# A language tower on one core: the MLP's norm and residual in two VectorE instructions a piece, weight copies placed among ScalarE's last norms, the last sample in halves, and a shared first down batch

### What does this kernel compute?

```python
x = x + h @ w2.T + b2                      # the MLP's residual
x = _layernorm(x, gamma, beta)             # norm 3
h = h + x                                  # outer residual
xn = _layernorm(h)                         # norm 4, no gamma or beta
scale = sigmoid(clip) * max(abs(xn)) / 127 # one number over all samples
xq = clip(round(xn / scale), -128, 127) * scale
prod = silu(xq @ gate_q.T) * (xq @ up_q.T)
out = h + quantised(prod) @ down_q.T       # again one scale over everything
```

### What was edited?

Six things are changed together.

1. Norm 3 and the outer residual: POOL adds beta to h_all of sample t-2, once attention has read it. DVE makes y2 = (y2 - mean) * gamma as soon as the mean is known, and h_all = y2 * rstd + h_all when rstd is there, one instruction per row block each. POOL's gamma and beta work on h1, DVE's tile addition and L1286 and L1297 are gone, and so is the tile h1.
2. DVE's order in a step: all of norm 3 up to y2 * gamma, then norm 4's statistics, then the low parts with h_all between them. Norm 4's mean * rstd takes two small instructions in place of one. The maxima of samples 13 and 14 are taken in step 19.
3. The last sample in halves: the second row block of its down product goes to another PSUM bank, DVE adds the residual and takes statistics of the first block while the second is multiplied, and in norm 4 DVE does the second block while ACT does the first.
4. ACT's weight copies: the gated and up weights and the load of the Silu table stand in step 18 ahead of that step's norm 4, the row scales behind it, and the down weights behind step 19's norm. PE waits for the down weights after `input_scale`.
5. The first down batch: DVE scales pieces 1 and 3 and ACT pieces 0 and 2; ACT goes on to batch 1 without waiting for DVE's clips of batch 0.
6. The row of output scales (orow) is made behind batch 0's clips.

```diff
-        h1 = [carve("work", [NT, D], F32) for _ in range(2)]
+        room["work"] += 2 * NT * D
         y2 = carve("work", [NT, D], F32)
...
+
+        def down_out(s, u, k):
+
+            return bank1[3][:, 0:D] if s == B - 1 and k == 1 else down_bank[u][:, k * D:(k + 1) * D]
...
                         for c in range(HC):
-                            mm = split_mm(down_bank[u][:, k * D:(k + 1) * D],
+                            mm = split_mm(down_out(s, u, k),
                                           [hid_hl[u][hl][:, c, k * P:(k + 1) * P] for hl in range(2)],
                                           [w2_hl[:, hl, c, :] for hl in range(2)], c == 0, c == HC - 1)
+                        if s == B - 1 and k == 0:
+                            mm.then_inc(sem("down_half"), 1)
                     mm.then_inc(sem("down_mm"), 1)
...
+            pe.wait_ge(sem("down_weights"), 1)
 
...
+                if t == B + 2:
+                    for w, dst in enumerate((wgT, wuT)):
+                        act.wait_ge(sem("wguT_mm"), w + 1)
+                        for c in range(DC):
+                            A(dst[:, c, :], bank2[w][:, 512 * c:512 * c + 384].bitcast(BF16), ACT.Copy)
+                    A(qs[:, 12:13], cols[:, 4:5], ACT.Silu)
                 s = t - 4
                 if live(s, B):
                     after(act, "nmr4", s + 1)
-                    for k in range(NT):
+                    for k in range(NT if s < B - 1 else NT - 1):
                         at = (s * NT + k) * D
                         A(x_all[:, at:at + D], h_all[:, at:at + D], ACT.Identity, scale=rstd[:, 1, k:k + 1],
                           bias=nmr[:, 1, k:k + 1]).then_inc(sem("x3"), 1)
+                if t == B + 2:
+                    act.wait_ge(sem("swd_mm"), 1)
+                    A(swd_r[:, :], bank1[3][:, 0:D], ACT.Copy).then_inc(sem("act_weights"), 1)
+                if t == B + 3:
+                    act.wait_ge(sem("wdT_mm"), 1)
+                    A(wdT[:, 0:3, :].rearrange("p i d -> p (i d)"), bank1[1][:, 0:384].bitcast(BF16), ACT.Copy)
+                    A(wdT[:, 3, :], bank1[1][:, 384:512].bitcast(BF16), ACT.Copy)
+                    A(wdT[:, 4, :], bank1[2][:, 0:128].bitcast(BF16), ACT.Copy)
+                    A(wdT[0:IR, 5, :], bank1[2][0:IR, 128:256].bitcast(BF16), ACT.Copy)
+                    A(wdT[IR:P, 5, :], bank1[2][IR:P, 256:384].bitcast(BF16), ACT.Copy).then_inc(sem("down_weights"), 1)
                 if isinstance(t, int) and t in (6, 8, 10):
                     n = (t - 6) // 2
...
 
             def down_act(t, u):
                 if isinstance(t, int) and t == 0:
-                    for lo in range(0, PW, PIECE):
+                    for lo in range(0, PW, 2 * PIECE):
                         A(pr[0][:, lo:lo + PIECE], work[:, lo:lo + PIECE], ACT.Identity, scale=qs[:, 5:6],
                           bias=cols[:, 6:7]).then_inc(sem("pr"), 1)
                 elif live(t, NB):
-                    after(act, "pq_sub", t - 1 + (PIECES - 1))
+                    if not (isinstance(t, int) and t == 1):
+                        after(act, "pq_sub", t - 1 + (PIECES - 1))
                     after(act, "pq_whole", t - 2)
                     A(pr[u], work[:, ds(t * PW, PW)], ACT.Identity, scale=qs[:, 5:6], bias=cols[:, 6:7]
                       ).then_inc(sem("pr"), 1)
-                    after(act, "pr", t + 1 + (PIECES - 1))
...
                 if isinstance(t, int) and t in (3, 4):
                     after(dve, "x1" if t == 3 else "yn", NT * B)
+
+                def largest_input(s):
+
+                    after(dve, "x3", NT * s + (NT if s < B - 1 else NT - 1))
+                    if s == B - 1:
+                        after(dve, "x3_last", 1)
+                    dve.tensor_reduce(amax[:, ds(s, 1)], x_all[:, slice_of(s)], AX.X, ALU.max,
+                                      apply_absolute_value=True).then_inc(sem("amax"), 1)
...
-                    for k in range(NT):
+                    for k in range(1 if s == B - 1 else 0, NT):
                         ins = dve.bn_stats(stats[:, 0, k, :], y2[:, k, :])
                     ins.then_inc(sem("bn3"), 1)
-                s = t - 4
-                hs = slice_of(s)
-                if live(s, B):
-                    after(dve, "h1_beta", s + 1)
-                    TT(h_all[:, hs], h_all[:, hs], h1[u].rearrange("p k d -> p (k d)"), ALU.add).then_inc(sem("h1"), 1)
-                s = t - 3
-                if live(s, B):
-                    own()
+                    if s == B - 1:
+                        after(dve, "bn3_first", 1)
                     after(dve, "bn3", s + 1)
                     for k in range(NT):
                         ins = dve.bn_aggr(mv[:, 0, k, :], stats[:, 0, k, :])
                     ins.then_inc(sem("ag3"), 1)
+                    after(dve, "ag3", s + 1)
+                    TS(veps[:, 0, :], mv[:, 0, :, 1], EPS_LN, None, ALU.add).then_inc(sem("veps3"), 1)
+                    for k in range(NT):
+                        ins = STT(out=y2[:, k, :], in0=y2[:, k, :], scalar=mv[:, 0, k, 0:1], in1=gamma_r[:, :],
+                                  op0=ALU.subtract, op1=ALU.mult)
+                    ins.then_inc(sem("y2_gamma"), 1)
                 s = t - 4
                 if live(s, B):
-                    own()
                     after(dve, "h1", s + 1)
                     for k in range(NT):
                         ins = dve.bn_stats(stats[:, 1, k, :], h_all[:, ds(s * (NT * D) + k * D, D)])
                     ins.then_inc(sem("bn4"), 1)
-                s = t - 3
-                if live(s, B):
-                    after(dve, "ag3", s + 1)
-                    TS(veps[:, 0, :], mv[:, 0, :, 1], EPS_LN, None, ALU.add).then_inc(sem("veps3"), 1)
-                s = t - 4
-                if live(s, B):
-                    own()
                     after(dve, "bn4", s + 1)
-                    after(dve, "x3", NT * s)
                     for k in range(NT):
                         ins = dve.bn_aggr(mv[:, 1, k, :], stats[:, 1, k, :])
                     ins.then_inc(sem("ag4"), 1)
                     after(dve, "ag4", s + 1)
                     TS(veps[:, 1, :], mv[:, 1, :, 1], EPS_LN, None, ALU.add).then_inc(sem("veps4"), 1)
+                if t == B + 3:
+                    largest_input(B - 3)
+                    largest_input(B - 2)
                 s = t - 1
                 if live(s, B) and part in (ALL, "up"):
                     hidden_low(s, 0)
                 s = t - 3
                 if live(s, B):
                     after(dve, "rstd3", s + 1)
-                    STT(out=nmr[:, 0, :], in0=mv[:, 0, :, 0], scalar=-1.0, in1=rstd[:, 0, :], op0=ALU.mult, op1=ALU.mult
-                        ).then_inc(sem("nmr3"), 1)
+                    after(dve, "y2_gamma", s + 1)
+                    after(dve, "h_beta", s + 1)
+                    for k in range(NT):
+                        at = (s * NT + k) * D
+                        ins = STT(out=h_all[:, at:at + D], in0=y2[:, k, :], scalar=rstd[:, 0, k:k + 1],
+                                  in1=h_all[:, at:at + D], op0=ALU.mult, op1=ALU.add)
+                    ins.then_inc(sem("h1"), 1)
                 s = t - 4
                 if live(s, B):
                     after(dve, "rstd4", s + 1)
-                    STT(out=nmr[:, 1, :], in0=mv[:, 1, :, 0], scalar=-1.0, in1=rstd[:, 1, :], op0=ALU.mult, op1=ALU.mult
-                        ).then_inc(sem("nmr4"), 1)
-                s = t - 3
-                if live(s, B):
-                    after(dve, "nmr3", s + 1)
-                    for k in range(NT):
-                        TS(y2[:, k, :], y2[:, k, :], rstd[:, 0, k:k + 1], nmr[:, 0, k:k + 1], ALU.mult, ALU.add
-                           ).then_inc(sem("y2n"), 1)
+                    after(dve, "x3", NT * s)
+                    for k in range(NT):
+                        ins = TS(nmr[:, 1, k:k + 1], mv[:, 1, k, 0:1], rstd[:, 1, k:k + 1], -1.0, ALU.mult, ALU.mult)
+                    ins.then_inc(sem("nmr4"), 1)
+                    if s == B - 1:
+                        after(dve, "nmr4", B)
+                        at = (B * NT - 1) * D
+                        TS(x_all[:, at:at + D], h_all[:, at:at + D], rstd[:, 1, NT - 1:NT], nmr[:, 1, NT - 1:NT],
+                           ALU.mult, ALU.add).then_inc(sem("x3_last"), 1)
                 s = t - 1
                 if live(s, B) and part in (ALL, "up"):
...
-                if live(s, B):
-                    after(dve, "x3", NT * s + NT)
-                    dve.tensor_reduce(amax[:, ds(s, 1)], x_all[:, hs], AX.X, ALU.max,
-                                      apply_absolute_value=True).then_inc(sem("amax"), 1)
+                if live(s, B) and s not in (B - 3, B - 2):
+                    largest_input(s)
...
-                    after(dve, "down_mm", s + 1)
                     after(dve, "x2b", s + 1)
-                    after(dve, "h1_gamma", s)
```

(47 more changed lines are left out.)

16 lines of the change are left out of this document (removed).

### What does the profiler show before the change?

One profiled execution on the slowest core, in us unless ns is written; L12 is line 12 of the kernel. 1 busy time (PEld: TensorE's weight loads), 2 busy tenths in 40 slices (PEclk: granted clock), 3 DMA queues, 4 the chain that ended last, 5 costly groups with the idle time before them and its releaser, 6 DMA issues. The chain is left out here.

```text
span 569.9 us, 15569 instructions
## 1 busy us (share of the span) xinstructions
PE 474.2 (83%) x5932; PEld 376.8 (66%) x5932; DVE 461.9 (81%) x981; ACT 392.4 (69%) x605; POOL 304.8 (53%) x350
## 2 busy tenths in 40 slices
PE   0045999999999999979889999999999148885886
PEld 0024787888888888768778889889888023332443
DVE  7845798899999998876577788888887529999797
ACT  1627778888888878868465669667554268785992
POOL 2012458888888888877276656665655423440000
PEclk9999999999999999989999999999999659998599
DMA  5251010001100100000050010000000000000134
GB/s 137 75 178 25 20 22 22 21 18 22 27 24 19 55 0 2 2 22 21 1 198 21 20 38 20 21 32 26 20 1 2 1 1 1 0 0 0 38 111 148
DMA packets 17458, 20.10 MB, mean 35 GB/s; under 512 B 2389, under 2 KB 14466, under 8 KB 17410
## 3 DMA queue, kind: packets, MB, share of 16 engines
q1 hardware_dynamic: 17410, 19.46, 11.0%
HBM read 11.05 MB, written 4.21 MB: 27 GB/s over the span
## 5 line engine op out<-in xcount | busy, mean ns | idle before, releaser
L1130 DVE SCALAR_TENSOR_TENSOR work<-work,bank 128x1024 f32<-128x1024 f32 x64 | 76.4, 1215 | 18.3 <-ACT work L757 16.6
L859 ACT ACTIVATE work<-bank,b_c 128x256 f32<-128x256 f32 x128 | 52.5, 468 | 51.4 <-PE bank L415 51.4
L415 PE MATMUL bank<-work,hid_w 128*128 128x256 f16 x768 | 86.5, 273 | 1.0 <-DVE work L1139 0.8
L415 PE MATMUL bank<-hid_w,work 128*128 128x256 f16 x768 | 86.3, 273 | 0.0
L415 PEld LDWEIGHTS bank<-work,hid_w 128*128 128x128 f16 x768 | 74.9, 98 | 10.1 <-DVE work L1139 1.1
L415 PEld LDWEIGHTS bank<-hid_w,work 128*128 128x128 f16 x768 | 75.2, 98 | 8.5
L1447 POOL TENSOR_TENSOR rstd<-veps,mhalf 128x2 f32<-128x2 f32 x64 | 51.3, 810 | 35.8 <-DVE veps L1269 31.0
L757 ACT ACTIVATE work<-bank,cols 128x1024 f32<-128x1024 f32 x32 | 33.9, 1110 | 32.2 <-PE bank L532 32.2
L1238 DVE TENSOR_TENSOR work<-work 128x1024 f16<-128x1024 f32 x32 | 44.0, 1374 | 12.3 <-ACT work L864 12.3
L415 PE MATMUL bank<-work,wqkv_hl 128*128 128x256 f16 x384 | 48.3, 277 | 4.9 <-DVE work L1151 4.9
L415 PEld LDWEIGHTS bank<-work,wqkv_hl 128*128 128x128 f16 x384 | 36.6, 99 | 14.8 <-DVE work L1151 5.3
(11 more groups left out here) (213 smaller groups left out, 1167.2 us busy)
## 6 DMA issues: line engine op xcount, KB each, us to landing
work<-x_all SPq DMA_DIRECT2D x16, 256.0 KB, 2.5
out_h<-x_all SPq DMA_DIRECT2D x7, 512.0 KB, 2.9
tokb<-in_x SPq DMA_DIRECT2D x16, 128.0 KB
tokb<-in_x SPq DMA_DIRECT2D x16, 122.0 KB
x_all<-in_w1T SPq DMA_DIRECT2D x1, 1024.0 KB, 5.0
x_all<-in_w2T SPq DMA_DIRECT2D x1, 1024.0 KB, 7.6
h_all<-in_wqkvT SPq DMA_DIRECT2D x1, 768.0 KB, 7.8
work<-in_w_down SPq DMA_DIRECT2D x1, 704.0 KB, 6.1
```

Source lines behind the costliest of these rows:

```text
L415: mm = pe.matmul(dst, lhs[a], rhs[b], start=first and n == 0, stop=last and n == 2)
L859: A(hid[k][:, g, :], bank2[k][:, g * S:(g + 1) * S], ACT.Gelu, scale=1.0 / WEIGHT_UP, bias=b1_c[:, c:c + 1]).then_inc(sem("gelu"), 1)
L1130: STT(out=f, in0=f, scalar=1.0, in1=bank2[k][:, :], op0=ALU.min, op1=ALU.max).then_inc(sem(name), 1)
```

### How fast was the old version?

| what | value |
|---|---|
| time of the profiled execution | 571.68 us |
| its span, first to last instruction | 569.9 us |
| mean granted TensorE clock | 0.954 |
| PE busy | 474.2 us (83%) |
| PE weight loads busy | 376.8 us (66%) |
| DVE busy | 461.9 us (81%) |
| ACT busy | 392.4 us (69%) |
| POOL busy | 304.8 us (53%) |

### What was expected?

PE bounds the MLP, a serial chain its end, PE then DVE the down stage. Base 571.68 - 8.3 - 2.3 = 561.1, plus half of the profiled execution's 0.84 below the median: 561.5 us, range 559.3 to 566.2.

### Faster or slower?

The edit saved 1.7% of the run time.

The changed kernel takes 563.38 us (median of four executions, 562.71 to 564.46) against 572.38 for the kernel before on the same chip (572.05 to 574.67): 0.9832 of it, 95% interval 0.9805 to 0.9859, or 9.0 us less. On another chip the pair gave 563.90 and 570.88, 0.9855 [0.9819, 0.9892]. The forecast was 561.5, 1.9 us too low and inside its range; two of its four terms were wrong, and a third lay beyond its upper bound.

A forecast was written before the change was run, and what follows sets the result against it.

The forecast's parts named there:

- MLP's middle, 0: MLP steps: DVE's list grows by 0.3 us to 10.1 of 10.92, hidden under PE, so nothing changes.
- rival 1: MLP: shared SBUF port holds new DVE instructions, turning the MLP over to DVE; slower, 576.7 us; chance 0.05.
- End of the MLP, -8.3: After the last down product: PE takes the diagonal at 450.65 in place of 458.99, saving 8.3 us (6.6 to 8.9).
- the list to the last maximum: End of the MLP: DVE's priced instructions from sample 14's residual, 435.6, to the last maximum at 449.35; 13.75 us expected.
- rival 3: End of the MLP: ACT's copies aren't hidden, falling before sample 14's norm 4; 3.8 us come back, 565.3; chance 0.06.
- Gated stage, 0: Gated stage: same length as before, 0.5 us either way.
- the same code 8.3 us earlier: Gated stage: its unchanged code would simply start 8.3 us earlier, with no change in length.
- the risk on the clock: Gated stage: when PE's low clock rises can differ by tenths, 0.5 us either way.
- First down batches, -2.3: Down stage start: sharing scaling removes PE's stop (1.15 us), an earlier high clock saves more; 2.3, between 1.15 and 2.9.

The follow-up runs named there:

- the pair with equal clocks: Change without all-reduce, gated weights loaded later, beta behind b2, last sample whole: with the old first down batch 562.24 us, with the shared one 559.10 us.

### Why was the prediction right or wrong?

- **MLP's middle, 0: wrong, +1.6,** of which 0.56 lie in the steps behind 300 (rival 1 in small: 0.45 of it is POOL's add, in two steps with weights that VectorE nearly fills), the rest in the stops at 293 and 299, where the load's landing alone varies by more than 1 us. I read the window from 300 on, where TensorE is busy throughout, and costed the first two steps by it; but there TensorE waits for VectorE, and a pair held to 1.88 us shows in full. That new instructions of that kind can be held was known from the row with 1549 ns.
- **End of the MLP, -8.3: right, 8.5,** with two smaller misses that nearly cancel: the list to the last maximum was 0.56 shorter than its sum, and 0.3 came back between the diagonal's product and its maximum. (The 14.85 us of the earlier trace rows begin at 444.14, behind the turned weights, and not at the last product's end.) One step in it saved nothing and cost 0.5: the halves. By the sum's own prices the whole residual with its statistics ends at 440.2 + 0.69 + 0.75 = 441.64, the halves at 441.55 + 0.43 = 441.98; that I did not compare. Copies left behind the last norm cost 3.75; that rival 3 had 3.8 is chance, as it put them ahead of sample 14's norm.
- **Gated stage, 0: wrong, +2.6** (1.0 to 4.1 over the runs). The step that failed is "the same code 8.3 us earlier". It has two inputs, the scale through ScalarE and the largest value through POOL, and only the first came that much earlier. Counted from the start of sample 14's residual, the scale was ready 8.5 us earlier, but the largest value only 5.1 (14.8 in place of 19.9). Before, POOL's 11.7 us ran beside the 5.8 from the largest value to the scale and the first batch behind it; afterwards the scale follows the largest value in 2.4. I put the risk on the clock.
- **First down batches, -2.3: the mechanism right, the size off.** TensorE's second batch follows the first after 0.51, or without a stop where the clock rises later, and the clock is at 1.00 within 8 us of the stage's start. In the pair with equal clocks the edit alone is 1.16, and the sum had 1.15 as its lower bound; the rest goes with the clock. The pair's 3.8 is beyond the upper bound of 2.9 because the sum kept batch 0 at 4.97 us on TensorE; it took 4.03, the clock rising within it, and VectorE's first product came 6.5 us into the stage where the sum had 7.3.
- **The sum.** 561.1 + 1.6 + 2.6 - 0.2 - 1.5 = 563.6, against 563.78 profiled. That the total is so near is luck: the misses have both signs.

### What carries over to other kernels?

When a gap closes, list everything that ran under it, on every engine, with its own start and end; POOL's "issue" pieces in the chain of waits count, though no engine is busy in them. Then ask of each whether anybody reads its result. And price an edit against the form it replaces, step by step, not only against the old time: the halves looked free in a sum whose total came out right.

### What did the runs show of the hardware?

- POOL's partition all-reduce of 128x1 is busy for 0.41 to 1.08 us, but between the value that releases it and POOL's next tile operation lie 10.8 to 12.4 us where nothing hides them: 3.7 to 3.9 us ahead of it and 6.3 to 7.5 us behind it, with nothing in POOL's timeline. The Trainium skill (GPSIMD Engine Reference, Instruction dispatch) says that the first call of freshly loaded code pays some 6 us for loading it, with no instruction to be seen in a profile. The stretches here are empty in the same way, one shorter and one longer than that; that they are loads of code, no row here shows. The second all-reduce, which POOL reaches after 12.5 us of idling, starts 0.14 us behind its input.
- TensorE's clock was at 1.00 some 5 to 8 us into the down stage in every trace with the shared first batch, and after 5 to 15 us in the four with the old one, where it fell back once behind a stop of 1.99 us. In the gated stage it fell back in two traces of seven, behind stops of 2.31 and 3.39 us, and not behind one of 2.96. With the shared batch the down stage was 37.2 long where the clock came up 4.7 to 5.6 us into it, and 37.7 to 37.8 where it came up after 6.8 to 7.9.
